# Scan stage of an eight-core convolution, attention and scan kernel: the low part of the second convolution, the channel gate's product and the groups' products in another order, and fewer warm-up products

### What is the reference?

```python
x = x + L0(gn(x)); x = x + L1(gn(x)); x = x + L2(gn(x)); x = x + L3(gn(x))   # gn: group norm, 32 groups

def L1(x):                                     # channel layer norm, gate, four scans
    xn = layernorm(x over channels, ln_g, ln_b)
    gate = sigmoid(relu(mean_l(xn) @ fc1_w.T + fc1_b) @ fc2_w.T + fc2_b)      # one number for each channel
    ys = [ss2d(chunk g of 64 channels of xn) for g in 0..3]
    xm = layernorm(concat(ys) * skip * xn * gate)
    return xm @ proj_w.T + proj_b

def ss2d(x):
    xd, z = split(x @ in_proj_w.T); z = silu(z)
    u = silu(depthwise_conv3x3(xd) + cb)       # the kernel folds in_proj into the nine taps
    dt, B, C = split(u @ xp_w.T)               # B and C: one number for each position
    delta = softplus(dt @ dtp_w.T + dtp_b); dA = exp(delta * -exp(A_log))
    h[l] = dA[l] * h[l-1] + (delta * u * B)[l];  y = h * C + Ds * u
    return (layernorm(y) * z) @ op_w.T

def L3(x):                                     # a score from the channel means mixes two of seven max pools
    s = relu(relu(mean(x) @ w1.T + b1) @ w2.T + b2)
    return frac_b * pool[q + 1] + frac_s * pool[q] + x
```

### Which lines change?

Before the first `gate`, the wait for `n1_0_0` and four warm-up products are dropped (`WARM_LN1` is 0). `convolve_low(1)` stands where `gate(1)` stood, ahead of `fc1`; `B` of part 0 is right behind `v`; `gate(1)` comes behind `B`; `C` of part 0, until now behind both halves of `convolve(1, ...)` too, is only parted from them by `fc2`, which moves behind `convolve(1, 1)`. `fc1` moves to bank 4 and `fc2` to bank 6. On VectorE the step `gate_in`, which reads `fc2`, moves from ahead of the first scan to behind `y0`. In the tail, 8 warm-up products instead of 11 stand ahead of the group sums, 5 instead of 4 and 1 behind them (with no wait between), and 4 instead of 5 behind `w2` (with no waits for `sc`).

```diff
-WARM_START, WARM_GN1 = 12, 8
-WARM_GN2, WARM_G2, WARM_ROWS, WARM_GN3 = 16, 8, 12, 11
+WARM_START, WARM_GN1, WARM_LN1 = 12, 8, 0
+WARM_GN2, WARM_G2, WARM_ROWS, WARM_GN3, WARM_GAP, WARM_SCORE = 16, 8, 12, 8, 5, 4
...
-banks("gz0_0=2 gz0_1=3 xd0_0=0 xd0_1=1 fc1=2 wpc=6 gz1_0=4 gz1_1=5 fc2=4 v0_0=6 v0_1=7 xd1_0=2 B0_0=0 B0_1=1 xd1_1=3")
+banks("gz0_0=2 gz0_1=3 xd0_0=0 xd0_1=1 fc1=4 wpc=6 gz1_0=4 gz1_1=5 fc2=6 v0_0=6 v0_1=7 xd1_0=2 B0_0=0 B0_1=1 xd1_1=3")
...
             inputs(0)
             increments(0)
+            scan(0)
+            summed(0)
             e.wait_ge(*pe_b.at("fc2"))
             e.tensor_tensor(GT[:, :], bank("fc2")[:, 0:2], COL[:, :, COLS.index("fc2_b")], ALU.add).then_inc(*dve_b.step("gate_in"))
-            scan(0)
-            summed(0)
             inputs(1)
...
-            e.wait_ge(*dve_c.at("n1_0_0"))
-            busy(4, 3)
+            busy(WARM_LN1, 3)
             gate(0)
             convolve_low(0)
             convolve(0, 0)
             convolve(0, 1)
-            gate(1)
+            convolve_low(1)
             s = take("fc1", dve_b.at("hm1"))
             ...
             by_group(0, "v", WD, "delta", act_b)
-            convolve_low(1)
             by_group(0, "B", XB, "ub")
+            gate(1)
             convolve(1, 0)
+            convolve(1, 1)
             s = take("fc2", dve_b.at("gate_in"))
             ...
             mm.then_inc(*pe_b.step("fc2"))
-            convolve(1, 1)
+            by_group(0, "C", XC, "hc")
...
-            by_group(0, "C", XC, "hc")
             by_group(1, "v", WD, "delta", act_b)
             by_group(1, "B", XB, "ub")
...
             busy(WARM_GN3, 3)
             group_sums(3, pe_l, dve_l)
-            busy(4, 3)
-            e.wait_ge(*act_l.at("gn_rstd3"))
-            busy(1, 3)
+            busy(WARM_GAP, 3)
             s = take("w1", act_l.at("hm3"))
...
-            busy(2, 3)
-            e.wait_ge(*act_l.at("sc"))
-            busy(2, 3)
-            e.wait_ge(*act_l.at("sc"))
-            busy(1, 3)
+            busy(WARM_SCORE, 3)
```

More of the change, by code:

```diff
@@ L88 @@
     "dve_scan":
-        "gap gap1 hm1 ub0_0 ub0_1 dbu0 gate_in scan0 hc0_0 hc0_1 y0 ub1_0 ub1_1 dbu1 scan1 hc1_0 hc1_1 gate_1p gate y1 gs "
+        "gap gap1 hm1 ub0_0 ub0_1 dbu0 scan0 hc0_0 hc0_1 y0 gate_in ub1_0 ub1_1 dbu1 scan1 hc1_0 hc1_1 gate_1p gate y1 gs "
         "yn0_0 yz0_0 yn0_1 yz0_1 xm0_0 yn1_0 yz1_0 yn1_1 yz1_1 xm0_1 xm1_0 xm1_1 var2_0 var2_1 r2_0_0 r2_1_0 x2_0_0 "
```

### What does the profiler show before the change?

How to read it: one execution, slowest core, us unless ns; L and a number is a source line. 1 busy time by engine, 2 the same in 40 slices (tenths; PEclk the granted TensorE clock), 3 DMA queues, 4 the chain that set the end, 5 groups by cost and what they waited for, 6 DMA issues and landing times.

```text
span 207.9 us, 2760 instructions; the slowest of 8 cores (205.4 to 207.9 us)
## 1 busy us (share of the span) xinstructions
PE 193.8 (93%) x998; PEld 93.2 (45%) x998; DVE 130.4 (63%) x253; ACT 113.3 (55%) x219; POOL 35.1 (17%) x28
## 2 busy tenths in 40 slices
PE   7989999989899999999999999999998988998991
PEld 2469565553323235445443532232435675644340
DVE  2541546969674434679951769866667725578994
ACT  2112446668588834459889694764950702055900
POOL 4000059895700300000000000003700000000000
PEclk9999899969999999999999999999999999999998
DMA  6999232150016000000000000000000000000002
GB/s 131 285 303 297 73 84 68 40 118 2 2 21 233 3 0 0 0 3 0 0 0 3 0 0 0 0 0 2 3 2 0 0 0 3 0 0 3 0 0 101
DMA packets 4186, 9.25 MB, mean 45 GB/s; under 512 B 909, under 2 KB 2189, under 8 KB 3790
## 3 DMA queue, kind: packets, MB, share of 16 engines
q1 hardware_dynamic: 3918, 8.56, 14.3%
q0 software_dynamic: 256, 0.52, 1.0%
HBM read 6.96 MB, written 0.52 MB: 36 GB/s over the span
## 4 chain that ended last, share of the span: by engine, by line
PE 71%; DVE 13%; DMA 6%; ACT 4%; issue 2%; SPq 1%; POOL 1%; DVEq 0%
PE PSB L1241 10%; PE PSB L1494 5%; DMA WDS<-in_wds 4%; PE PSB L1485 4%; PE PSB L1383 4%; PE PSB L1320 4%; PE PSB L1532 3%; PE PSB L1670 3%; PE PSB L1372 3%; PE PSB L1261 3%; DVE BIG L1166 3%; PE PSB L1608 3%; PE PSB L1272 2%; DVE BIG L1173 2%; PE PSB L1399 2%; PE PSB L1223 2%
## 5 line engine op out<-in xcount | busy, mean ns | idle before, releaser
L1223 PE MATMUL PSB<-WARM 128*128 128x512 f16 x109 | 27.8, 399 | 2.8 <-DVE EPS L734 1.5
L823 DVE TENSOR_REDUCE NEGMAX<-PSB 128x2 f32<-128x512 f32 x32 | 20.1, 679 | 3.6 <-PE PSB L1357 3.6
L428 ACT ACTIVATE BIG<-PSB 128x512 f32<-128x512 f32 x32 | 17.3, 600 | 5.9 <-PE PSB L1372 5.6
L1223 PEld LDWEIGHTS PSB<-WARM 128*128 128x128 f16 x109 | 10.7, 105 | 17.2 <-issue 4.2
L723 POOL MEMSET BIG<- 128x5780 f32 x1 | 4.9, 4915 | 71.6 <-PE PSB L1543 71.6
L1357 PE MATMUL PSB<-KST,QST 96*128 96x256 f16 x64 | 12.2, 282 | 1.9 <-DVE NEGMAX L823 1.2
L1372 PE MATMUL PSB<-QST,KST 98*128 98x512 f16 x32 | 11.8, 396 | 0.6 <-ACT BIG L428 0.4
L1699 PE MATMUL PSB<-BIG,WDS 128*128 128x512 f32 x22 | 9.7, 596 | 0.5 <-ACT OFF L644 0.5
L1357 PEld LDWEIGHTS PSB<-KST,QST 96*128 96x128 f16 x64 | 5.4, 99 | 10.3 <-DVE NEGMAX L823 6.3
L352 ACT ACT_TABLE_LOAD x7 | 9.0, 1283 | 0.8 <-PEq L1780 0.7
L505 ACT ACTIVATE BIG<-PSB,SQUARE 64x512 f32<-64x512 f32 x8 | 7.3, 912 | 3.1 <-PE PSB L1485 3.0
(11 more groups left out here) (258 smaller groups left out, 376.5 us busy)
## 6 DMA issues: line engine op xcount, KB each, us to landing
WIDE<-in_wide SPq DMA_DIRECT2D x1, 1280.0 KB, 5.8
BIG<-in_cw SPq DMA_DIRECT2D x1, 1152.0 KB, 12.8
X<-in_x SPq DMA_DIRECT2D x4, 256.0 KB, 5.5
WDS<-in_wds SPq DMA_DIRECT2D x1, 1024.0 KB, 9.3
QST<-QH SPq DMA_DIRECT2D x16, 64.0 KB, 2.1
SQUARE<-in_square SPq DMA_DIRECT2D x1, 556.5 KB
WKV<-in_wkv SPq DMA_DIRECT2D x1, 512.0 KB, 11.3
QST<-QL POOLq DMA_DIRECT2D x8, 64.0 KB, 2.3
```

What stands on the lines that cost most here:

```text
L428: e.activation(PROB[:, 8 * u + n, :], bank(f"st{u}_{n}")[:, :], ACT.Exp).then_inc(*act_a.step(f"p{u}_{n}"))
L823: e.tensor_reduce(NEGMAX[:, u, 2 * n:2 * n + 2], bank(f"s{u}_{n}")[:, :].rearrange("p (t k) -> p t k", t=2), AX.X, ALU.max, negate=True).t ...
L1223: e.matmul(PSB[k][:, :], WARM[:, 0:P], WARM[:, :], start=True, stop=True)
```

### How long did it take before?

| | before |
|---|---|
| measured, median of 3 runs | 209.0 us (208.7 to 210.02) |
| profiled execution, its own time | 209.66 us |
| its span, slowest core (7) | 207.9 us; all cores 205.4 to 207.9 |
| TensorE busy | 193.8 us (93%) |
| VectorE / ScalarE busy | 130.4 us (63%) / 113.3 us (55%) |
| chain that ended last | PE 71%, DVE 13%, DMA 6%, ACT 4%, issue 2% |
| TensorE busy, 108 to 116 us, core 7 | 7.98 of 8.00 us |
| TensorE busy, 116 to 124 us, core 7 | 7.51 of 8.00 us |
| TensorE busy, 124 to 152 us, core 7 | 28.00 of 28.00 us |
| TensorE busy, 190 to 195 / 195 to 204 us, core 7 | 3.75 of 5.00 / 8.52 of 9.00 us |
| granted TensorE clock in all of these stretches, core 7 | 1.00 |

### Did it help?

New time over old: 0.9903, so faster.

| | before | after |
|---|---|---|
| measured, median of 16 runs | 209.12 us | 207.1 us |
| ratio, 95% interval | | 0.9903 (0.9886 to 0.992) |
| span of the profiled execution, slowest core | 207.9 us (core 7) | 205.1 us (core 5) |
| TensorE busy | 193.8 us | 191.3 us |
| mean product of the WP1 weights (L1499) to the first sum of the output (L1205) | 107.89 to 108.01 us on the 8 cores | 105.61 to 105.77 us |

A forecast was written before the change was run, and what follows sets the result against it. TensorE was taken to bound the scan stage, VectorE the tail's end. Scan terms 0.86 + 0.25 + 0.45, about 1.55 us, plus 0.15 us in the tail gave 209.0 - 1.7 = 207.3 us, between 206.6 and 208.3.

The forecast's parts named there:

- Four warm-ups ahead of the first gate product: Scan stage, ahead of the first `gate`: nothing awaited comes later without them, so the first convolution and its Silu end 0.86 us earlier.
- The longer product under the first Silu: Gap of 0.34 us ahead of `v`: the low part, 2.11 us, replaces the gate's product as cover; some 0.25 us go.
- `fc2` and `C` under the second Silu: Gap of 0.49 us ahead of `v` of part 1: `fc2` and `C`, 2.5 us, cover the Silu's 2.3; 0.45 us won.
- `C` and `y0` keep their distance to `v`: Scan stage, behind `v`: `C`, the scan and `y0` move with it, so later products find no new wait; no size given.
- Changes of the tile shape: Scan stage: no term given; the reordering removes no product, so can only win TensorE's idle time, plus the dropped warm-ups.
- The tail: Ahead of the group sums: three warm-ups (0.65 us) go, but VectorE's pool step lasts until 189.43; 0.15 us won.
- The way to slower: Tail: clock falls to 1.2 GHz, pool products grow 4 us, end 3 us late: 210.3 us; slower by over 1%: 0.05.

### Why was the prediction right, and which of its steps missed?

The main cause of the gain is the scan stage, where TensorE bounds the time and reaches the product `v` of part 1 2.05 us sooner: 0.86 us from the dropped warm-up products and 1.19 us from the new order. The tail takes another 0.24 us off the distance in the trace. The forecast was 207.3 us and 207.1 was measured, against 209.12; but the forecast's 1.7 us was put together from terms of which one was too large, two too small and one, 0.53 us, was missing. In the trace the whole change is worth 2.3 us; that the measured gain of 2.0 us lies nearer to the 1.7 is partly luck.

**Four warm-ups ahead of the first gate product: right.** They were forecast at 0.86 us, since nothing behind them was still awaited. With them alone dropped, the gate product came 0.86 us sooner behind its predecessor and `v` of part 1 kept its distance to it (23.64 to 23.66 us against 23.61 to 23.64). The kernel took 212.63 instead of 213.7 us, ratio 0.9969 (0.9937 to 1.0).

**The longer product under the first Silu: the term was mis-sized.** The prediction took 0.25 us for the low part of the second convolution standing where the shorter gate product stood (by its own 2.11 us it is 0.2 us longer), and said that the gap ahead of `v` of part 0 would shrink. `v` (the first product behind a convolution that reads the Silu's output) waits for the Silu of the first convolution, which starts when that convolution ends, so the distance from the convolution's end to `v` can't shrink by any filling: it was 2.43 us before (105.59 to 108.02) and is 2.50 after (104.67 to 107.17), as the Silu took 2.37 us instead of 2.29. What is won is that 2.11 us of work are done under the Silu instead of 1.91, so 0.20 us less is left behind it; less the 0.07 that makes 0.13 us.

**`fc2` and `C` under the second Silu: right, and a little more.** Forecast 0.45 us for moving the small product `fc2` from between the two convolutions to behind them. Before, TensorE idled 0.49 us ahead of `v` of part 1; after, `v` follows `C` with no idle time. From the convolution's end to `v` it is 2.39 us in both kernels (118.76 to 121.15 and 116.65 to 119.04), and `v` starts 0.05 us behind the Silu's end in both. What left the path is `fc2` ahead of that end, 0.53 us, and the cover of 2.39 us only just suffices. With `fc2` put back between the two convolutions the idle time was 0.48 us again, and `v` of part 1 came 0.65 us later. The prediction also held that `C` and `y0` keep their distance to `v`. They don't: `C` starts 1.93 us ahead of it instead of 2.48, and `y0` is ready 2.10 us behind its start instead of 1.55. This cost nothing, since the first product that reads `y0` still starts 1.5 us after that.

**Changes of the tile shape: missing from the sum, 0.53 us.** The prediction held that a reordering removes no work of TensorE and so can win idle time alone. That step is wrong. In the kernel before, the gate product behind a convolution took 1.91 us, and after, behind `B`, 1.72; `v` and `B` took 3.87 apart and take 3.67 together; the convolutions took 4.23 us from end to end, without `fc2`, and take 4.09. With 0.13 and 0.53 this makes the 1.19 us that the new order saves. The weight load shows the mechanism, first in the timeline of the kernel before (PEld is the load, PE the product):

```profile
105.52 0.30 PEld L1463 LDWEIGHTS PSB<-G,SQUARE 128*128 128x128 f32 x2 [0.43 <-issue]
105.52 1.98 PE L1463 MATMUL PSB<-G,SQUARE 128*128 128x512 f32 x4
```

and then in that of the kernel after:

```profile
110.25 0.19 PEld L1463 LDWEIGHTS PSB<-G,SQUARE 128*128 128x128 f32 x1 [0.24 <-issue]
...
110.68 1.88 PE L1463 MATMUL PSB<-G,SQUARE 128*128 128x512 f32 x4
```

Behind a product with another tile (128x64 there) the weights are loaded when that product is through. Behind one with the same 128x128 tile they are loaded 0.43 us ahead, while it still runs, unless the product waits for another engine: `v` of part 1 has the tile of `C` ahead of it, but its load waited for the Silu and stands at its own start. On the way into a 128x128 tile the data type is not what counts. In the kernel before, the first gate product (fp32) stood behind fp16 warm-ups of 128x128 (L1223) and took 1.72 us; an fp32 product of 128x128 behind an fp32 one of 64x64 took 1.91 (L1494 behind L1532):

```profile
97.67 1.72 PE PSB L1463 x4
...
124.85 1.84 PE PSB L1532 x4
126.70 1.91 PE PSB L1494 x4
```

On the way back into the fp16 convolution the runs don't tell type and tile apart. The Trainium skill, "TensorE: Matmul & The Clock Gate", section "Step-by-step: what each phase is for", says that TensorE can pull a weight load ahead of products in flight when the row groups don't conflict or the load goes to the background buffer; the 0.43 us of the second excerpt show such a load, and the first excerpt shows one that was not pulled ahead. As a test of the price, one half of `B` was moved out of its row of equal tiles and between the two convolutions: with the same products and no new wait, `v` of part 1 came 0.33 us later (one execution, the same within 0.04 us on all eight cores).

**The tail: right in kind, mis-sized.** The prediction let VectorE read the group sums sooner, once three warm-ups ahead of them are gone. Forecast 0.15 us, measured in the trace 0.24 us with the tail's edit alone and the same in the whole change. The prediction counted VectorE's pool step to the end of its record, 189.43, and let the read of the sums, at 189.60, move up to there. But here VectorE starts an instruction before the record of the one before it ends: after, the pool step runs from 186.60 for 0.69 us, and the read starts at 187.22, 0.07 us before its end.

**The way to slower: it exists, on few cores, and was priced too high.** The prediction named a fall of the granted clock to 1.2 GHz in the tail, under which TensorE's pool products would grow by 4 us and end 3 us late. With the tail's edit alone, two of eight cores had a granted clock of 0.50 from 194 to 196 us; their 22 pool products took 11.4 instead of 9.9 us and the last sum ended 0.74 us late. The clock was low for a part of these products only. In the profiles of the four kernels with the new tail, 4 of 32 cores show this (the two outside the tail's edit ran on a chip whose clock was 0.81 there already, and their last sum ended 1.3 us late); in the three profiled kernels with the old tail none of 24 does. In the profiled execution of the whole change no core shows it, so it cost nothing there.

It may be what holds the measured gain (2.0 us, 1.7 to 2.4) under the 2.3 us of the trace. In 8 of the 15 executions behind the ratio the slowest core has a mean granted clock of 0.976 to 0.983, and their median is 207.3 us; in the other 7 it has 0.986 to 0.989, and their median is 206.7 us. With the tail's edit alone, the two cores with the fall in the tail and an earlier one near 44 us had 0.981, and the core with the earlier one only had 0.990. If the low means are falls in the tail, they take back more than the 0.24 us that the tail wins. This is not shown: only one of the 15 was profiled, the interval holds both values, and the kernel after with the old tail was not tried.

### What carries over to other kernels?

Where an engine waits for another engine's pass over its last result, the distance is fixed by that pass: put the longest independent work there, and count as won what leaves the path, not the gap that is filled. On TensorE, keep products with the same tile together, because a change of tile exposes a weight load: 0.2 us here into fp32 128x128 tiles, and some 0.12 us on the way back into the convolution. Warm-up products with nothing awaited behind them are plain cost; those in a stretch where TensorE really idles can be thinned only as far as every core keeps its clock. Look at all cores and at several executions, not only at the slowest core of one.

### What did the runs show of the hardware that was not expected?

- A change of tile shape costs time on TensorE although no work is added: an island of one fp32 half product between two parts of a convolution took 1.06 instead of 0.86 us and the whole 0.33 us more.
- Distances inside a stage repeat to 0.03 us over the eight cores (22.44 to 22.46 us), while spans of one kernel's cores differ by 3 us (201.8 to 205.1): a change of 0.3 us is read from the distance and not from the time.
- The chip on which the orders were tried ran its last 40 us at a granted clock of 0.81 on most cores. There the stretch from the attention products to the group sums took 11.74 us with the old tail and 11.00 with the new one, so the three dropped warm-ups saved 0.74 us instead of 0.24.
